# Attention: values for two groups of heads at a time in products of 256 columns, five probability tiles, one power buffer

### Which function is being tuned?

```python
x = L0_attn_a_hidden_states                      # (4, 512, 512)
x = x + attention(_layernorm(x))
...
def proj(W, b):
    return (hidden_states @ W.T + b).reshape(B, S, H, hd).transpose(0, 2, 1, 3)
q, k, v = (proj(Wq, bq), proj(Wk, bk), proj(Wv, bv))
scores = jnp.einsum('bhqd,bhkd->bhqk', q, k) / math.sqrt(hd)
...
smoothness = -jnp.abs(scores[..., 1:] - scores[..., :-1]).mean(axis=-1, keepdims=True)
...
scores = scores - truth_penalty + balance_adjustment + order_bonus + justice_adjustment + harmony_smooth
attn = jax.nn.softmax(scores, axis=-1)
out = jnp.einsum('bhqk,bhkd->bhqd', attn, v)
...
def _quantized_matmul(x, w, scale):
    wq = w.astype(jnp.float8_e4m3fn).astype(x.dtype)
    return jnp.einsum('bsi,io->bso', x, wq) * scale
```

### Which lines change?

The values of two neighbouring groups (eight heads, 256 features) are now made together, for two of the four token tiles in one part: a part is two tiles of four products of 256 columns, and fills one bank. The tile of tokens is the stationary operand as before, and is loaded half as often. Part -1 is made in steps 13 and 14 of the first group (G = 0), and part G in step 15 of group G and step 1 of group G + 1, for G = 0 to 14. Steps 0 and 2 make no values any more, and nothing of the values is left for the stretch after the last group. VectorE adds the bias to a part in step 3, as before, and for part -1 in step 15 of the first group.

The value buffer is twice as large, so that other buffers give way: five probability tiles instead of six, and one power buffer instead of two. VectorE's masking for the rounding of weights now waits until GpSimd has finished the piece before, and moves from steps 4, 6, 12 to steps 4, 8, 13. The buffer `rz` gets a place of its own.

```diff
@@ -46,7 +46,7 @@
 ROW_R = KSTK
 KALL = KSTK + 4
-NPT = 6
+NPT = 5
 ROW_TERMS = 64 + 3 * HG
@@ -253,7 +253,7 @@
                 return [NO - TT + t, NO - TT + t + 1] if t < TT else []
             DIFF, PROB, VSUM, PA, PB = 3, 4, 5, 6, 7
-            place = {"s0": PROB, "s1": VSUM}
+            place = {"s0": PROB, "s1": VSUM, "v-1": VSUM}
             place |= {f"o{NO + t}": (0, 1, PB, 2)[t] for t in range(TT)}
@@ -265,11 +265,15 @@
             for G in range(NG + 2):
                     order += [f"s{G + 1}"]
+                if 1 <= G < NG:
+                    order += [f"v{G - 1}"]
                 if 1 <= G <= NG:
-                    order += [f"v{G - 1}", f"r{G - 1}"]
+                    order += [f"r{G - 1}"]
                 order += [f"o{u}" for u in outputs(G)]
                     order += [f"k{G + 2}", f"q{G + 2}"]
+                if G == 0:
+                    order += ["v-1"]
             order += [f"o{NO + t}" for t in LAST]
@@ -308,7 +312,7 @@
             sems += [f"w_in{j}" for j in range(3)] + [f"kept{j}" for j in range(3)]
                     "Ds": ([KSTK, 2, HG, SEQ], F32R), "E": ([P, 2, SEQ], F32),
-                    "PT": ([P, NPT, SEQ], F32),
+                    "PT": ([P, NPT, SEQ], F32), "rz": ([P, SEQ], F32),
                     "nmax": ([P, RING], F32), "Z": ([P, RING], F32), "U": ([P, RING], F32), "Ab": ([P, RING], F32),
@@ -318,11 +322,22 @@
                 ph["tmp"], ph["Qs"], ph["Ks"] = halves, ring_q, ring_k
                 q32, dk, k2 = (ph["qdk"][:, i, :] for i in range(3))
-                V = att_tail[:, 0:2 * TT * P].rearrange("p (b t n) -> p b t n", b=2, t=TT)
-                wq8 = att_tail[:, 2 * TT * P:2 * TT * P + 3 * 512].rearrange("p (j n) -> p j n", j=3)
-                power = att_tail[:, 2 * TT * P + 3 * 512:2 * TT * P + 5 * 512].rearrange("p (j n) -> p j n", j=2)
-                rz = att_tail[:, 2 * TT * P + 5 * 512:]
-                ph["N"] = att_tail[:, 2 * TT * P:2 * TT * P + TT * DM].rearrange("p (t n) -> p t n", t=TT)
+                nV = 4 * TT * P
+                V = att_tail[:, 0:nV].rearrange("p (b t n) -> p b t n", b=2, t=TT)
+                wq8 = att_tail[:, nV:nV + 3 * 512].rearrange("p (j n) -> p j n", j=3)
+                power = att_tail[:, nV + 3 * 512:nV + 4 * 512]
+                rz = ph["rz"]
+                ph["N"] = att_tail[:, nV:nV + TT * DM].rearrange("p (t n) -> p t n", t=TT)
+                def value_part(G):
+                    j = (G + 1) // 2
+                    return j, 2 * ((G + 1) % 2)
+                def valued(eng, g):
+                    eng.wait_ge(ph["v_ready"], 2 * (g // 2) + 2)
@@ -405,7 +420,7 @@
                     def reload(b):
                         filled(sp, f"q{GROUPS * b + 3}")
-                        filled(sp, f"v{GROUPS * b + 3}")
+                        filled(sp, f"v{GROUPS * b + 2}")
                         sp.dma_start(XB[:, b], x[b].rearrange("(t p) n -> p t n", p=P)).then_inc(ph[f"first{b}"], 16)
@@ -480,13 +495,18 @@
                         if k == KT - 1:
-                    def value(G, t):
-                        if G == 0 and t == 0:
+                    def value(G, e):
+                        j, t0 = value_part(G)
+                        t = t0 + e
+                        if G < 0 and e == 0:
                             pe.wait_ge(ph["w_v"], 16)
+                            pe.wait_ge(ph["stat_read"], 4)
                         for k in range(KT):
-                            mm = pe.matmul(at(f"v{G}")[:, t * P:(t + 1) * P], nT(G)[:, k, t * P:(t + 1) * P],
-                                           att_w[:, 2, k, features(G)], start=(k == 0), stop=(k == KT - 1))
-                        if t == TT - 1:
+                            mm = pe.matmul(at(f"v{G}")[:, 2 * P * e:2 * P * (e + 1)], nT(2 * j)[:, k, t * P:(t + 1) * P],
+                                           att_w[:, 2, k, 2 * P * (j % 2):2 * P * (j % 2 + 1)],
+                                           start=(k == 0), stop=(k == KT - 1))
+                        if e == 1:
                             mm.then_inc(ph["filled"], 1)
@@ -558,7 +578,7 @@
                         gm, im = divmod(m, GT)
                         if im == 0:
-                            pe.wait_ge(ph["v_ready"], gm + 1)
+                            valued(pe, gm)
                         p = m // PAIR
@@ -574,7 +594,8 @@
                                 pe.wait_ge(ph["stat_read"], 4)
                             h, k = pair_order(im + e)
-                            pe.matmul(to[HD * h:HD * (h + 1), :], V[:, gm % 2, k, HD * h:HD * (h + 1)],
+                            v = P * (gm % 2) + HD * h
+                            pe.matmul(to[HD * h:HD * (h + 1), :], V[:, gm // 2 % 2, k, v:v + HD],
                                       ph["PT"][:, (m + e) % NPT, :], start=(k == 0), stop=(k == TT - 1),
@@ -591,16 +612,18 @@
                             key_stats(G + 1, range(2 * i, 2 * i + 2))
-                        if i == GT - 1 and G < NG:
+                        if i == GT - 1 and G < NG - 1:
                             if G + 2 < NG:
                             value(G, 0)
-                        if i < TT - 1 and 1 <= G <= NG:
-                            value(G - 1, i + 1)
+                        if i == 1 and 1 <= G < NG:
+                            value(G - 1, 1)
                         if i == TT and 1 <= G <= NG:
-                            pe.wait_ge(ph["v_ready"], G)
+                            pe.wait_ge(ph["v_ready"], min(G + 1, NG))
+                            if G == NG:
+                                out_read(outputs(NG - 1)[1])
                             pe.wait_ge(ph["shift"], G)
@@ -634,6 +657,8 @@
                                 else:
                             project(G + 2, "q", i - 11)
+                        if G == 0 and i in (13, 14):
+                            value(-1, i - 13)
@@ -870,14 +895,15 @@
                         dve.tensor_copy(ph["stat"][:, g % GROUPS, 1], src[:, 1]).then_inc(ph["stat_read"], 1)
                     def value(G):
+                        j, t0 = value_part(G)
                         filled(dve, f"v{G}")
-                        if G >= 2:
-                            dve.wait_ge(ph["pv"], GT * (G - 1))
-                        if G == 0:
+                        if j >= 2:
+                            dve.wait_ge(ph["pv"], GT * (2 * j - 2))
+                        if G < 0:
                             dve.wait_ge(ph["rows_in"], 16)
-                        src = at(f"v{G}")[:, :].rearrange("p (t n) -> p t n", t=TT)
-                        bias = row[:, 1, features(G)].unsqueeze(1).to_broadcast([P, TT, P])
-                        dve.tensor_tensor(V[:, G % 2], src, bias, ALU.add).then_inc(ph["v_ready"], 1)
+                        src = at(f"v{G}")[:, :].rearrange("p (t n) -> p t n", t=2)
+                        bias = row[:, 1, 2 * P * (j % 2):2 * P * (j % 2 + 1)].unsqueeze(1).to_broadcast([P, 2, 2 * P])
+                        dve.tensor_tensor(V[:, j % 2, t0:t0 + 2], src, bias, ALU.add).then_inc(ph["v_ready"], 1)
@@ -897,9 +923,9 @@
                         dve.wait_ge(ph[f"w_in{j}"], 16 * (G + 1))
-                        if q >= 2:
-                            dve.wait_ge(ph["rounded"], q - 1)
-                        dve.tensor_scalar(power[:, q % 2].bitcast(I32), wq8[:, j].bitcast(I32), 0x7F800000, None,
+                        if q >= 1:
+                            dve.wait_ge(ph["rounded"], q)
+                        dve.tensor_scalar(power.bitcast(I32), wq8[:, j].bitcast(I32), 0x7F800000, None,
                                           ALU.bitwise_and).then_inc(ph["power"], 1)
@@ -978,10 +1004,12 @@
                             split_difference(1)
                             stats(G + 1)
-                        if i == 3 and 1 <= G <= NG:
+                        if G == 0 and i == 15:
+                            value(-1)
+                        if i == 3 and 1 <= G < NG:
                             value(G - 1)
-                        if i in (4, 6, 12) and G < FT:
-                            exponents(G, (4, 6, 12).index(i))
+                        if i in (4, 8, 13) and G < FT:
+                            exponents(G, (4, 8, 13).index(i))
                         if i == TT + 1 and 1 <= G <= NG:
@@ -1090,7 +1118,7 @@
                         q = 3 * G + j
-                        w, s = wq8[:, j], power[:, q % 2]
+                        w, s = wq8[:, j], power
                         pool.wait_ge(ph["power"], q + 1)
                             .then_inc(ph["q_chain"], 1)
```

### Where does the old version spend its time?

How to read it: one execution, slowest core, us unless ns; L and a number is a source line. 1 busy time by engine, 2 the same in 40 slices (tenths; PEclk the granted TensorE clock), 3 DMA queues, 4 the chain that set the end, 5 groups by cost and what they waited for, 6 DMA issues and landing times.

```text
span 1512.1 us, 20453 instructions
## 1 busy us (share of the span) xinstructions
PE 1456.8 (96%) x6816; PEld 1010.9 (67%) x6816; DVE 1056.2 (70%) x1993; ACT 775.3 (51%) x1675; POOL 490.7 (32%) x544
## 2 busy tenths in 40 slices
PE   6799999999999999999999999999999989999998
PEld 3455555555555554468888888677777768888886
DVE  6778888888888888534544547788888884545444
ACT  2678888777777778732121224655555632121210
POOL 4566666666665330200100103333323400101010
PEclk9789999999999999999999999999999999999999
DMA  9977776676666453252000001000001014000000
GB/s 290 120 127 118 116 138 106 106 133 106 105 106 112 64 64 43 70 216 84 1 0 1 1 15 52 19 1 1 1 1 43 1 52 164 29 0 28 1 28 28
DMA packets 64985, 101.71 MB, mean 67 GB/s; under 512 B 5589, under 2 KB 26845, under 8 KB 64881
## 3 DMA queue, kind: packets, MB, share of 16 engines
q1 hardware_dynamic: 64448, 99.62, 32.3%
q10 hardware_dynamic: 432, 0.79, 0.3%
HBM read 48.59 MB, written 13.63 MB: 41 GB/s over the span
## 4 chain that ended last, share of the span: by engine, by line
PE 80%; DVE 10%; DMA 4%; ACT 2%; issue 2%; SPq 1%; POOL 0%; ACTq 0%; DVEq 0%
PE bank L1259 23%; PE bank L1275 11%; PE bank L577 7%; PE bank L478 5%; PE bank L1574 4%; PE bank L487 4%; PE bank L497 4%; PE bank L525 3%; PE bank L537 3%; PE bank L553 3%; PE bank L1534 3%; PE bank L1536 3%; PE bank L1535 3%; DVE att_E L964 2%; DMA ring_q<-halves 2%
## 5 line engine op out<-in xcount | busy, mean ns | idle before, releaser
L1335 ACT ACTIVATE ffn_h<-bank,col 128x512 f32<-128x512 f32 x96 | 66.2, 690 | 398.3 <-PE bank L1259 398.3
L1373 DVE SCALAR_TENSOR_TENSOR ffn_h<-bank,col,ffn_h 128x512 f32<-128x512 f32 x96 | 72.1, 751 | 258.6 <-PE bank L1259 258.6
L808 ACT ACTIVATE att_PT<-bank,coef 128x512 f32<-128x512 f32 x256 | 174.6, 685 | 64.2 <-PE bank L553 63.0
L1198 POOL TENSOR_TENSOR X<-X,ffn_N 128x512 f32<-128x512 f32 x28 | 35.6, 1301 | 494.8 <-DVE ffn_N L1364 494.8
L964 DVE SCALAR_TENSOR_TENSOR att_E<-bank,att_nmax,att_E 128x512 f32<-128x512 f32 x256 | 189.7, 741 | 2.6 <-ACT att_E L766 2.1
L893 DVE TENSOR_REDUCE att_nmax<-bank 128x1 f32<-128x512 f32 x256 | 174.5, 682 | 12.5 <-PE bank L525 12.1
L766 ACT ACTIVATE att_E<-bank,att_nmax 128x512 f32<-128x512 f32 x256 | 175.5, 685 | 10.4 <-DVE att_nmax L893 10.3
L537 PE MATMUL bank<-att_Ds,ring_q 96*128 96x512 f32 x256 | 170.5, 666 | 6.1 <-DVE att_Ab L959 3.3
L478 PE MATMUL bank<-X,wreg 128*128 128x512 f32 x256 | 137.7, 629 | 0.8 <-ACT X L737 0.8
L583 PE MATMUL bank<-att_PT,ones 128*32 128x512 f32 x512 | 134.7, 605 | 0.0
L577 PE MATMUL bank<-att_PT,wreg 128*32 128x512 f32 x512 | 134.7, 605 | 0.0
(11 more groups left out here) (245 smaller groups left out, 3405.0 us busy)
## 6 DMA issues: line engine op xcount, KB each, us to landing
ring_k<-halves SPq DMA_DIRECT2D x48, 256.0 KB, 5.8
att_Ds<-halves SPq DMA_DIRECT2D x48, 256.0 KB, 6.1
ring_q<-halves SPq DMA_DIRECT2D x45, 256.0 KB, 10.2
ffn_q<-wreg SPq DMA_DIRECT2D x36, 256.0 KB, 10.7
ffn_wf<-ffn_q SPq DMA_DIRECT2D x12, 768.0 KB, 7.9
X<-x SPq DMA_DIRECT2D x8, 1024.0 KB, 5.5
out<-X SPq DMA_DIRECT2D x16, 256.0 KB, 2.0
wreg<-w_gate SPq DMA_DIRECT2D x12, 256.0 KB, 3.0
```

The source lines that it names most:

```text
L808: act.activation(ph["PT"][:, m % NPT, :], prob_bank(m)[:, :], ACT.Exp, scale=coef[:, C_A:C_A + 1]).then_inc(ph["prob"], 1)
```

### What were the times without the change?

| | before |
|---|---|
| median of three runs | 1518.15 us |
| the profiled execution, its own time | 1513.91 us |
| its span | 1512.1 us |
| TensorE (PE) busy | 1456.8 us, 96% of the span |
| VectorE (DVE) busy | 1056.2 us, 70% |
| ScalarE (ACT) busy | 775.3 us, 51% |
| GpSimd (POOL) busy | 490.7 us, 32% |
| granted TensorE clock, mean | 0.986 |
| 94 to 622 us: PE, DVE, ACT busy | 521.2, 450.0 and 429.8 of 528 us |

### Did it help?

Change in run time: +0.69%.

The changed kernel takes 1527.25 us (median of 5 runs, 1524.63 to 1531.60) against 1518.15 us (median of 5, 1514.49 to 1520.63): slower by 9.1 us, ratio 1.0069 with a 95% interval of 1.0048 to 1.0089 (the two medians alone give 1.0060). The profiled execution took 1527.25 us, with a span of 1525.5 us against 1512.1 us. The profiled execution of the kernel before (1513.91 us) was 4.2 us under its median, so that the two profiles stand 13.4 us apart and not 9.1.

What follows compares the result with a forecast made beforehand. TensorE was taken to bound the kernel where the change acts: 1518.15 + 10.6 (bare step) - 2 (products) - 3 (end) + 1 (start) = 1524.8, shaded to 1524 us, range 1514 to 1531 us.

Steps and rivals of the forecast that it cites:

- The wide products: Value products of 256 columns: about 1 us saved over 64 quarters, 2 us off allowed with the bubbles around them.
- The bare step: Step 2 without value work hardly shortens, waiting for ScalarE, while step 1 grows: 0.76 us lost a group, 10.6 us in 14.
- ScalarE ahead in the long step: ScalarE may run ahead in the lengthened step 1: the sum of 1524.8 us shaded to 1524 us.
- The end: The last group's four value quarters (4 x 0.89 us) leave the tail, where the shift's chain takes over: 3 us off.
- The start: New first part adds 3.4 us at the first group; VectorE's 2.28 us stall should swallow most: 1 us on.
- The buffers: Five tiles cost nothing, as probability matmuls already follow the weighing; the power buffer's wait falls in slack.
- The way the time would have ended faster: VectorE's backlog shrinking in steps 1 to 4 repays step 2's stall, first group's stall goes: 1513 us; faster, chance 0.22.

Runs made afterwards that it cites:

- the second tile in step 2: Changed kernel with the second tile of each part made in step 2 of the next group instead of step 1: 1524.37 us against 1517.32 us, ratio 1.0048.

### Why was the prediction right, and which of its steps missed?

The forecast was 1524 us, in a range of 1514 to 1531 us, with slower the likeliest; 1527.25 us was measured, 9.1 us over the kernel before where 5.9 us were forecast. The main cause is the one it named. The change takes the value work out of step 2 of each group of heads and puts it into step 1, and step 2 can't become shorter, because TensorE's next probability matmul waits until ScalarE has taken the absolute sum and then an exponential. Two kernels show it that make the first six of a part's eight value products in steps 15 and 0 and differ only in whether the last two stand in step 1 or in step 2: 1523.8 and 1517.9 us, 37.77 and 37.05 us for each later group. Moving one quarter of the values out of step 2 in the old kernel, and nothing else, cost 12.8 us (1530.16 against 1517.32 us). With the whole change kept and its value work spread over four steps again, the time was 1515.13 us, that of the kernel before within the noise (1517.32 us). Below, the early groups are groups 2 to 5 and the later ones groups 6 to 13, and step i runs from the difference matmul of step i - 1 to that of step i.

Point by point:

- The wide products save little. Forecast: 2 us off, from 0.89 us for eight instructions of 128 columns against 0.86 us for two of 512. In the changed kernel eight instructions of 256 columns take 1.73 us, and with the work spread as before, a later group takes 37.04 us instead of 37.08, an early one 34.59 instead of 34.76: 8 x 0.04 + 4 x 0.17 = 1.0 us. Of this 4 x 0.08 us come with the buffers and the shifted masking alone, with which an early group takes 34.68 us, so that about 0.7 us are left for the products. The ratio of the kernel with the work spread, 0.9991 (0.9975 to 1.0006), doesn't tell this from nothing. The Trainium skill (TensorE: Matmul & The Clock Gate, "Wait — 56ns, not 53.3ns?") has matmuls back to back start N / 2.4 GHz and about 2.5 ns apart, so that the fixed part of a matmul is small. This case's traces agree, with two such distances for each instruction: 0.89 us / 8 = 111 ns for one of 128 columns, 0.86 us / 2 = 0.43 us for one of 512.
- The bare step. Forecast: at least 1.79 us from the difference matmul of step 1 to the probability matmul of step 2, and 0.76 us lost a group, 10.6 us in 14 groups. Measured: 1.94 us, and 0.68 us lost in a later group. The forecast had taken 0.89 us for the value quarter of step 2, where it took 0.81 us, and this alone turns its 0.76 into 0.68 us. That just 0.68 us were measured is in part chance: the 1.94 us would make it 0.83 us, and the other steps gave 0.15 us back. The forecast also took all 14 groups alike, and there the term was mis-sized upwards: the early groups lost only 0.35 us each. Of their steps, step 5, where TensorE waits for VectorE, gave 0.2 us back. Step 7 gave 0.3 us back and step 8 took 0.1 us more, but that is the shifted masking and no payback: with the buffers and the masking alone step 7 takes 1.38 us, and in the old kernel with a bare step 2 it stays at 1.67 us. Group 14 lost 0.9 us (36.84 against 35.96 us) in the kernel with the last two products in step 1, whose clock held there, and group 15 nothing. Together 7.7 us, with what the products save already inside, where the forecast had 10.6 - 2 = 8.6 us. Against the same wide products spread over four steps, a later group loses 0.72 us and an early one 0.52 us, which makes about 8.7 us with group 14 (an estimate) for the term of 10.6 us.
- ScalarE ahead in the long step. The forecast was shaded by 0.8 us for it. ScalarE was ahead, idle for 1.11 us, and it helped nothing, as its next job needs the difference that TensorE makes last in the step.
- The end. Forecast: 3 us off, as the last group's value quarters leave it. This step failed. The last step of group 15 lost its quarter and stayed at 1.37 us (1.39 before), as it now waits 0.64 us for VectorE, and after it the probability matmuls wait for ScalarE, 0.68 and 1.23 us, where value work stood before. From the last difference matmul to the feed-forward layer the changed kernel took 39.8 us against 38.9, with a fall of the clock, and the kernel with the last two products in step 1 took 38.2 us without one: 0.7 us off, not 3. These steps became bare just as step 2 did, and the forecast applied its own rule only to step 2.
- The start. Forecast: 1 us on for the first part of the values. Measured: 1.2 us off up to group 2 (65.6 against 66.8 us), as a stall of 2.28 us on VectorE shrank to 0.67 us. The clock moves between its levels in this stretch in every trace, so the sign isn't shown.
- The buffers. Forecast: nothing. With five tiles, one power buffer and the shifted masking alone the ratio was 1.0007 (0.9994 to 1.0019).
- What was not forecast at all is the clock. In the profiled execution of the changed kernel it fell in groups 6 and 14 and once in the last stretch, and cost about 1.4, 1.3 and 1.6 us there (39.16 against 37.76 us in the other later groups; 38.11 against 36.84 us and 39.8 against 38.2 us in the kernel with the last two products in step 1). How much of the median is the clock isn't shown, and it looks little: that other kernel, whose clock held through the steps in its profiled execution, stood 8.6 us above the kernel before measured beside it (1523.80 against 1515.16 us), and the changed kernel 9.1 us.

The errors partly cancel. For the groups and the products together the forecast had 8.6 us where 7.7 us came, and at the end it took 3 us off where 0.7 us came; for the start it put 1 us on where no sign is shown, and the lower clock, some 4 us in the profiled execution, was in no term. That 1524 us lies only 3 us from the measured time is in part luck. The way the time would have ended faster, with the wait of step 2 paid back by VectorE, showed in step 5 of the early groups alone, with 0.2 us a group.

### What carries over to other kernels?

Where several engines hand tiles to each other step by step, a step has a least length, set by the chain from one engine to the next and back, whatever the busy share of the bounding engine says. Extra work on that engine is free up to this length and costs its full time above it, so spread it evenly over the steps that have nothing else to do, and before moving it ask of the step it leaves: what will this step wait for then? When two orders of the same work differ, compare step lengths from start to start of one repeated instruction; the sums of idle time hide most of it.

### What did the runs show of the hardware?

The granted clock of TensorE fell in the middle of a dense stretch. From 250.0 to 256.6 us TensorE was busy for all of the 6.6 us by the profile, and then the clock averaged 0.58 from 257.8 to 261.2 us, most of it at the lower of its two levels, 1.2 instead of 2.4 GHz. What stood just before, in TensorE's timeline of the changed kernel:

```profile
256.70 0.40 PE L545 MATMUL bank<-ring_k,ring_q 96*128 96x512 f32 x1
256.94 0.28 PE L529 MATMUL bank<-gmask,att_qdk 128*128 128x4 f32 x2
257.09 0.36 PE L531 MATMUL bank<-att_meanw,att_qdk 128*128 128x4 f32 x2
257.31 0.36 PE L529 MATMUL bank<-gmask,att_qdk 128*128 128x4 f32 x2
257.53 0.36 PE L531 MATMUL bank<-att_meanw,att_qdk 128*128 128x4 f32 x2
257.76 3.17 PE L506 MATMUL bank<-wreg,X 128*128 128x256 f32 x8
```

These are the key statistics, eight instructions with 4 columns each, in step 0 and again in step 1. They count as busy and stream few columns. In the two kernels whose step 0 has no value work, the statistics of the two steps stand with little between them, and only in these two did a fall begin between 100 and 580 us: two in the changed kernel (257.8 and 561.6 us) and three with the second tile in step 2 (about 115, 187 and 443 us), all of them in step 1 or 2 of a group. In the other six kernels, that of before among them, none began there. But between 580 and 600 us, in the last steps of group 14, the clock fell in four kernels, and three of these have value work in step 0, so a fall has other occasions too. That is one profiled execution of each, so the link with the statistics is possible, not shown. The Trainium skill (TensorE: Matmul & The Clock Gate, Part 1, "What's actually happening") says that the throttled state is the default and that activity releases it; this trace agrees in so far as the clock was back at 1.00 in the dense matmuls after the fall (263 to 269 us). The fall itself came in a stretch that the profile has as busy all the time.
